# Eight-core recurrent attention with a ternary feed-forward: other steps for the weight pipeline and for layer norm

## The diff under test

The single table of slots is split in two. `sum_slots` keeps the places of the 64 sums. `Tern` gives each part of the work on the 64 tiles a step of its own: with n counted in steps from the first chunk after the sums, tile i is rounded at step 2i, signed at 2i+1, turned at 2i+2 and stored at 2i+4, and it is loaded at step 2i-2, so that two steps lie between the load's place in the queue and the rounding. The combinations of a group of four tiles stand in steps 0, 1 and 4 of an even chunk and 1, 2 and 3 of an odd one, and their stores in steps 3 and 5. A tile still takes two steps on average, four tiles a chunk, and the instructions are the same. Layer norm does one chunk's tile per chunk: statistics for c+4 in step 3 (odd c) or 4 (even c), the rest of the variance one step later in program order, and the normalization for c+3 in step 0. The store of a pair of normalized chunks moves from step 7 of odd chunks to step 7 of even ones.

```diff
--- before.py
+++ after.py
@@ -98,19 +98,58 @@
             self.ev[u] = n
 
 
-def first_ln(c, CH):
+def norm_steps(c, CH):
 
     if c == 0:
-        return 2
-    return c + 3 if c % 2 == 1 and c + 3 < CH else None
-
-
-def tern_slots(CH):
-
-    where = [(c, s) for c in range(CH) for s in ((1, 2, 3, 6, 7), (1, 2, 3, 5, 7))[c % 2]][:65]
-    c0 = where[-1][0] + 1
-    where += [(c, s) for c in range(c0, CH) for s in ((1, 2, 6, 7), (1, 5, 6, 7))[c % 2]]
-    return {w: j for j, w in enumerate(where[:134])}
+        st, rs, no = {0: 2, 3: 3, 7: 4}, {0: 2, 3: 3, 7: 4}, {1: 2, 4: 3}
+    elif c % 2 == 1:
+        st, rs, no = {3: c + 4}, {4: c + 4}, {0: c + 3}
+    else:
+        st, rs, no = {4: c + 4}, {5: c + 4}, {0: c + 3}
+    return [{s: cc for s, cc in at.items() if cc < CH} for at in (st, rs, no)]
+def sum_slots(CH):
+    where = [(c, s) for c in range(CH) for s in ((1, 2, 3, 6, 7), (1, 2, 3, 5, 7))[c % 2]]
+    return {w: j for j, w in enumerate(where[:64])}
+class Tern:
+    def __init__(self, first):
+        self.first = first
+    def _tile(self, c, s, lag):
+        n = 8 * (c - self.first) + s - lag
+        return n // 2 if n >= 0 and n % 2 == 0 and n // 2 < 64 else None
+    def rounded(self, c, s):
+        return self._tile(c, s, 0)
+    def signed(self, c, s):
+        return self._tile(c, s, 1)
+    def turned(self, c, s):
+        return self._tile(c, s, 2)
+    def loaded(self, c, s):
+        return self._tile(c, s, -2)
+    def kept(self, c, s):
+        i = self._tile(c, s, 4)
+        return i if i is not None and i % 4 != 1 else None
+    def summed(self, c, s):
+        v = c - self.first - 1
+        at = ({0: (0,), 1: (1, 2), 4: (3,)}, {1: (0, 1), 2: (2,), 3: (3,)})[c % 2]
+        return [(v, m) for m in at.get(s, ())] if 0 <= v < 16 else []
+    def sums_kept(self, c, s):
+        v = c - self.first - 1
+        return [(v, {3: 0, 5: 1}[s])] if 0 <= v < 16 and s in (3, 5) else []
 
 
 def build(T=4096):
@@ -118,7 +157,8 @@
     NT = CH // 2
     NG = 2 * CH
     dense = Dense(CH)
-    tern_at = tern_slots(CH)
+    sum_at = sum_slots(CH)
+    tern = Tern(max(c for c, _ in sum_at) + 1)
     nc = bass.Bass("TRN2", target_bir_lowering=False)
 
     dx = nc.dram_tensor("x", [T, D], F32, kind="ExternalInput")
@@ -448,13 +488,18 @@
                     e.wait_ge(q_c01, 16 * units)
                     e.wait_ge(q_c23, 16 * units)
 
-                def at_slot(j):
-                    if 1 <= j <= 64:
+                def weights(c, s):
+                    j = sum_at.get((c, s), 0)
+                    if 1 <= j:
                         load_w(j + 1)
-                    elif 66 <= j < 128:
-                        load_w(j)
-                    if 66 <= j < 130:
-                        turn_w(j - 66)
+                    i = tern.loaded(c, s)
+                    if i is not None and i >= 2:
+                        load_w(64 + i)
+                    elif i == 1:
+                        load_w(65)
+                    i = tern.turned(c, s)
+                    if i is not None:
+                        turn_w(i)
 
                 load_x(0)
                 e.dma_start(consts[:, :], dconst[:, :]).then_inc(q_const, 16)
@@ -472,12 +517,14 @@
                 load_w(1)
                 store_xn(0)
                 for c in range(CH):
-                    ln = first_ln(c, CH)
+                    turned = norm_steps(c, CH)[2]
+                    if c > 0:
+                        turned = {s + 1: cc for s, cc in turned.items()}
                     for s in range(8):
-                        if ln is not None and s in (1, 4):
-                            turn_xn(ln + s // 4)
-                            if ln + s // 4 + 1 < CH:
-                                load_x(ln + s // 4 + 1)
+                        if s in turned:
+                            turn_xn(turned[s])
+                            if turned[s] + 1 < CH:
+                                load_x(turned[s] + 1)
                         if c == 0 and s == 6:
                             store_xn(1)
                         if c == CH - 3 and s in (2, 3, 4, 5):
@@ -497,15 +544,14 @@
                                 turn_z(c + 1)
                             if s == 6 and c > 0:
                                 store_yp(c - 1)
+                            if s == 7 and 2 <= c // 2 + 1 < NT - 2:
+                                store_xn(c // 2 + 1)
                         else:
                             if s == 5 and c + 1 < CH:
                                 turn_kp(c + 1)
                             if s == 6 and c + 1 < CH:
                                 turn_z(c + 1)
-                            if s == 7 and (c + 3) // 2 < NT - 2 and c + 1 < CH:
-                                store_xn((c + 3) // 2)
-                        if (c, s) in tern_at:
-                            at_slot(tern_at[(c, s)])
+                        weights(c, s)
                         if c == CH - 2 and s == 7:
                             stored(16)
                             e.wait_ge(s_xn, CH)
@@ -633,13 +679,10 @@
                     for s in range(8):
                         if s == 4 and c + 1 < CH:
                             spread(c + 1)
-                        j = tern_at.get((c, s), 0)
-                        if j >= 71 and (j - 71) % 4 == 0 and (j - 71) // 4 < 16:
-                            store_comb((j - 71) // 4, 0, q_c01)
-                        if j >= 73 and (j - 73) % 4 == 0 and (j - 73) // 4 < 16:
-                            store_comb((j - 73) // 4, 1, q_c23)
-                        if 68 <= j < 132 and (j - 68) % 4 != 1:
-                            store_plain(j - 68)
+                        for v, b in tern.sums_kept(c, s):
+                            store_comb(v, b, (q_c01, q_c23)[b])
+                        if tern.kept(c, s) is not None:
+                            store_plain(tern.kept(c, s))
                 e.wait_ge(s_ST, NG)
                 e.wait_ge(s_st, NG)
                 e.wait_ge(s_dense, len(dense.order))
@@ -1125,12 +1168,12 @@
                                     late = u
                                 else:
                                     softplus(u)
-                        if tern_at.get((c, s), 64) < 64:
-                            sums(tern_at[(c, s)])
-                        elif 64 < tern_at.get((c, s), 64) < 129:
-                            from_int(tern_at[(c, s)] - 65)
-                        if first_ln(c, CH) is not None and s in (0, 3):
-                            rstd(first_ln(c, CH) + s // 3)
+                        if (c, s) in sum_at:
+                            sums(sum_at[(c, s)])
+                        if tern.signed(c, s) is not None:
+                            from_int(tern.signed(c, s))
+                        if s in norm_steps(c, CH)[1]:
+                            rstd(norm_steps(c, CH)[1][s])
                 evict(("wo", CH - 1, 0))
                 evict(("wo", CH - 1, 1))
 
@@ -1352,14 +1395,13 @@
                         e.tensor_tensor(o[3], t[3], o[2], ALU.subtract,
                                         saturate=False).then_inc(s_comb, 1)
 
-                def tern(c, s):
-                    j = tern_at.get((c, s), 0)
-                    if j == 64:
+                def weights(c, s):
+                    if (c, s) == (tern.first - 1, 7):
                         thresholds()
-                    if 65 <= j < 129:
-                        to_int(j - 65)
-                    if 69 <= j < 133:
-                        combine((j - 69) // 4, (j - 69) % 4)
+                    if tern.rounded(c, s) is not None:
+                        to_int(tern.rounded(c, s))
+                    for v, m in tern.summed(c, s):
+                        combine(v, m)
 
                 def diff(dst, a, b):
                     e.tensor_tensor(dst[:, :], a[:, :], b[:, :], ALU.subtract).then_inc(s_t, 1)
@@ -1399,15 +1441,15 @@
                 decay(0)
                 for c in range(CH):
                     nxt = c + 1 < CH
-                    ln = first_ln(c, CH)
+                    st_at, _, no_at = norm_steps(c, CH)
                     for s in range(8):
                         if c % 2 == 1 and s == 7 and nxt:
                             decay(c + 1)
                         (step_a, step_b, step_c, step_d)[s % 4](c, s // 4)
-                        if ln is not None and s in (0, 3):
-                            stats(ln + s // 3)
-                        elif ln is not None and s in (1, 4):
-                            norm(ln + s // 4)
+                        if s in st_at:
+                            stats(st_at[s])
+                        if s in no_at:
+                            norm(no_at[s])
                         if c % 2 == 0:
                             if s == 3 and nxt:
                                 of_k(c + 1)
@@ -1420,7 +1462,7 @@
                                 of_k(c + 1)
```

(2 more changed lines are left out.)

## The program it belongs to

```python
def _layernorm(x, axis=-1, eps=1e-5):
    m = jnp.mean(x, axis=axis, keepdims=True)
    v = jnp.var(x, axis=axis, keepdims=True)
    return (x - m) / jnp.sqrt(v + eps)

def attn(x, W_q, W_k, W_v, Wg_K, bg_K, Wg_C, bg_C, W_o):        # 16 heads of 64
    q, k, v = x @ W_q, x @ W_k, x @ W_v
    aK, aC = sigmoid(x @ Wg_K + bg_K), sigmoid(x @ Wg_C + bg_C)
    def step(carry, inp):                                        # one position
        S_K, C_QV, G = carry
        ...
        C_QV_prev = aC_t[..., None] * C_QV
        k_t_C = einsum('bhk,bhkv->bhv', k_t, C_QV_prev)
        G = aK_t[..., None] * G + k_t[..., :, None] * k_t_C[..., None, :]
        S_K = gate_outer * S_K + k_t[..., :, None] * k_t[..., None, :]
        C_QV = C_QV_prev + q_t[..., :, None] * v_t[..., None, :]
        o_t = einsum('bhk,bhkv->bhv', q_t, S_K @ C_QV - G)
        ...
    return out @ W_o

def _ternary(w):
    scale = jnp.maximum(jnp.mean(jnp.abs(w)), 1e-08)
    return jnp.clip(jnp.round(w / scale), -1.0, 1.0)

def ffn(x, W1, b1, W2, b2):                                      # W1 4096 x 1024, W2 1024 x 4096
    h = gelu(x @ _ternary(W1).T + b1)
    return h @ _ternary(W2).T + b2

xn = _layernorm(x)
y = x + attn(xn, ...) + ffn(xn, ...)
```

## Baseline

| what | us |
|---|---|
| time, median of 3 runs | 1963.99 (1955.56 to 1971.45) |
| time of the profiled execution | 1949.55 |
| its span, slowest core | 1947.7 (all cores 1935.0 to 1947.7) |
| TensorE matmuls busy | 1785.5 (92%) |
| VectorE busy | 1224.2 (63%) |
| ScalarE busy | 924.8 (47%) |
| GpSimd busy | 89.3 (5%) |
| 64 tiles rounded, first to last start | 521.0 to 1090.8 |

### Profiler output for the unedited kernel

The page is one execution under the profiler, slowest core; times in us unless marked ns, Lnnn a source line. Parts: engine busy times, 40 slices in busy tenths (PEclk is TensorE's granted clock), DMA queues, the critical chain, the costliest instruction groups (busy, mean ns, idle before and its releaser), DMA issues.

```text
span 1947.7 us, 45886 instructions; the slowest of 8 cores (1935.0 to 1947.7 us)
## 1 busy us (share of the span) xinstructions
PE 1785.5 (92%) x17232; PEld 1163.0 (60%) x17360; DVE 1224.2 (63%) x1944; ACT 924.8 (47%) x1764; POOL 89.3 (5%) x123
## 2 busy tenths in 40 slices
PE   3779999999988988988988999999999999999999
PEld 1456566656654655654655667484848484848484
DVE  1256565656676777777777664757575757565656
ACT  3346756666655655655655544060606060606060
POOL 1000000000001011111111100000000000000000
PEclk9989999999998999999999999999999999999999
DMA  9945553455276465486565573213021212020301
GB/s 169 198 120 137 152 157 110 137 153 158 77 166 161 104 177 165 113 179 155 115 165 134 153 222 115 93 38 100 32 96 36 93 38 99 33 98 33 101 31 60
DMA packets 210301, 227.62 MB, mean 117 GB/s; under 512 B 141316, under 2 KB 157860, under 8 KB 209192
## 3 DMA queue, kind: packets, MB, share of 16 engines
q1 hardware_dynamic: 198840, 196.90, 36.5%
q0 software_dynamic: 11248, 27.79, 6.5%
HBM read 157.01 MB, written 47.19 MB: 105 GB/s over the span
## 4 chain that ended last, share of the span: by engine, by line
PE 80%; ACT 6%; DMA 4%; issue 4%; another core or an unknown queue 3%; DVE 2%; SPq 1%; ACTq 0%; DVEq 0%
PE pD L702 15%; PE pD L683 11%; PE pU L968 7%; PE pU L946 7%; PE pB L968 6%; PE pB L946 5%; PE pS L968 4%; PE pD L746 4%; PE pS L946 4%; PE pT L968 3%; DMA wstage<-w 3%; PE pT L946 3%; ACT e_scr L1034 1%; PE pD L732 1%
## 5 line engine op out<-in xcount | busy, mean ns | idle before, releaser
L1034 ACT ACTIVATE e_scr<-pD 128x512 f32<-128x512 f32 x128 | 76.3, 596 | 156.7 <-PE pD L702 156.7
L1246 DVE TENSOR_TENSOR M_sb<-pU,consts_s 128x512 bf16<-128x512 f32 x128 | 82.3, 684 | 104.8 <-PE pU L804 104.8
L702 PE MATMUL pD<-wgk_sb,xn_fm 128*128 128x512 bf16 x512 | 137.8, 418 | 0.8
L702 PE MATMUL pD<-wv_sb,xn_fm 128*128 128x512 bf16 x465 | 113.0, 379 | 21.0 <-ACT V_tm L1028 16.8
L683 PE MATMUL pD<-xn_fm,wq_sb 128*128 128x256 f16 x1024 | 121.2, 275 | 10.9 <-DMA xn_fm<-xn_tm 4.9
L702 PE MATMUL pD<-wgc_sb,xn_fm 128*128 128x512 bf16 x511 | 125.0, 389 | 5.1 <-issue 2.7
L1147 ACT ACTIVATE cpx<-pU 128x512 f32<-128x512 f32 x38 | 22.7, 597 | 223.6 <-PE pU L946 216.4
L746 PE MATMUL pD<-wo_sb,attn 128*128 128x512 bf16 x495 | 114.4, 379 | 11.7 <-ACT V_tm L1028 8.7
L683 PE MATMUL pD<-xn_fm,wk_sb 128*128 128x256 f16 x1024 | 119.3, 276 | 4.0 <-DMA wk_sb<-wk 4.0
L968 PE MATMUL pB<-W2q,h_fm 128*128 128x512 fp8e4 x512 | 115.7, 379 | 0.0
L683 PEld LDWEIGHTS pD<-xn_fm,wq_sb 128*128 128x128 bf16 x1024 | 97.5, 98 | 25.5 <-issue 13.2
(11 more groups left out here) (186 smaller groups left out, 3960.8 us busy)
## 6 DMA issues: line engine op xcount, KB each, us to landing
wstage<-w SPq DMA_DIRECT2D x96, 512.0 KB, 4.7
wstage<-w SPq DMA_DIRECT2D x64, 256.0 KB, 4.1
xB_sb<-x SPq DMA_DIRECT2D x32, 512.0 KB, 4.2
y<-xB_sb SPq DMA_DIRECT2D x32, 512.0 KB, 5.0
x_sb<-x SPq DMA_DIRECT2D x31, 512.0 KB, 4.8
ypart<-out_sb SPq DMA_DIRECT2D x32, 256.0 KB, 3.1
yp_sb<-ypart SPq DMA_DIRECT2D x32, 256.0 KB, 2.7
xnpart<-xn_fm SPq DMA_DIRECT2D x14, 512.0 KB, 5.7
```

The source lines that it names most:

```text
L702: mm = e.matmul(out[:, :], xn_fm[(cc // 2) % 2][:, at:at + 128], W[n][:, D * k + 512 * h:D * k + 512 * (h + 1)], start=(kind == "v" and k ...
L1034: e.activation(e_scr[:, 512 * h:512 * (h + 1)], src[:, :], AF.Exp, scale=-1.0).then_inc(s_ev, 1)
L1246: return e.tensor_tensor(four(dst, 128), four(src[:, :], 128), mask[:, None, :].to_broadcast([128, 4, 128]), ALU.mult)
```

## Measured

The edit saved 3.0% of the run time.

The kernel with the change takes 1907.72 us (median of 4 runs, 1892.43 to 1907.93), against 1967.72 us for the kernel before in the same comparison. The ratio is 0.9696, with an interval of 0.9619 to 0.9773. That is 3% faster, about 60 us, where 46 us were forecast.

A forecast was written before the change was run, and what follows sets the result against it. TensorE was taken to bound both phases; stop and clock together 50 us, less 5 us of short waits, gave 45 us less than 1964, about 1919. It predicted 1918 us, range 1897 to 1942.

The forecast's parts named there:

- The stop ends: While the 64 tiles are prepared, TensorE's eight waits for step d's first addition, 42.9 us, nearly vanish: about 40 us.
- It comes from loads queued too late: In odd chunks VectorE idles 4.31 us for a tile queued one slot earlier, delaying step d's addition; two steps' lead removes this.
- The clock: In the stretch of tiles the clock rises from 0.95 towards 0.98; stop and clock together may reach 50 us.
- A little comes back: Step 4 of even chunks holds some 6 us of VectorE work in a row; short waits return perhaps 5 us.
- the slower way that the prediction named: Dense VectorE steps 0 and 4 plus a late load cost each of 16 chunks 4 us: 1985 us; slower, chance 0.03.
- Layer norm moves almost nothing: Layer norm in every chunk moves almost nothing, as TensorE shows no wait for it.

## Review

### Why the prediction was right, and where it missed

The main cause of the measured outcome is that TensorE no longer stops once in every odd chunk while the ternary tiles are made. It waited there for the first addition of VectorE's step d, 38.6 us in 8 stops (mean of 8 cores), because VectorE itself waited for a tile that was loaded too late, right ahead of this addition; after the change it never does. The 16 chunks in which tiles are prepared fell from 575.1 to 522.5 us. These 52.6 us cover the whole difference of the two profiled executions, 51.5 us in the mean span of the cores. The timed runs differ by 60 us, as the kernel before took 1955.56 to 1971.45 us in them and 1949.55 in the profiled one; no run took this rest apart.

**The stop ends: right.** The prediction took the stop for worth 40 us and said that it would nearly vanish. It was 38.6 us and is 0.

**It comes from loads queued too late: right in kind, and most of it.** In the kernel before, 31.7 of the 32.2 us that VectorE waited for tiles on the slowest core stood at one place, ahead of this addition. With all tile loads but the first three left out, and the old steps kept, the 16 chunks took 537.0 us, 38 less than before. With the whole change but each load queued one step ahead of its rounding instead of two, they took 544.6 us, 22 more than with the whole change. But VectorE's own work in odd chunks is a part too: where no load was waited for, seven stops of 1.45 to 1.63 us stayed, and an eighth of 4.95 us behind a tile that was still loaded, 15.4 us in all as a mean of the cores. And the total of VectorE's waits says little: in the kernel with the loads one step ahead they added up to 73.8 us on its slowest core, against 32.2 us in the kernel before, and it was still 31 us faster on the 16 chunks than the kernel before. Its longest wait, 4.40 us right ahead of the addition in an even chunk, stopped TensorE for 1.73 us, as TensorE still had work for most of it.

**The clock: right in kind, sized too small.** The prediction gave the stop and the clock together 50 us, so 10 for the clock. The difference between the 52.6 us and the 38.6 us of stops is 14 us. The trace before shows where it goes. In the 10 us ahead of one stop, its 6 us, the 4 us behind it and the next 10 (start and length of the stretch, busy times, and the granted clock as the third figure from the end):

```profile
680.00:690.00 10.00, 9.38 (x135) 5.58 (x137) 8.20 (x14) 5.67 (x12) 2.79 (x4) 1.00 0.70 157
690.00:696.00 6.00, 0.02 (x2) 0.05 (x3) 2.98 (x5) 2.08 (x3) 0.54 (x1) 0.73 1.19 226
696.00:700.00 4.00, 4.00 (x18) 1.64 (x19) 4.00 (x8) 1.64 (x2) 0.23 (x1) 0.55 1.09 385
700.00:710.00 10.00, 9.79 (x96) 5.24 (x97) 6.71 (x10) 6.10 (x10) 0.85 (x2) 1.00 0.47 135
```

and TensorE's timeline at the same place:

```profile
695.98 0.61 PE L770 MATMUL pB<-ERKn,IRZ 64*128 64x128 bf16 x8 [6.02 <-DVE sumst L1277]
...
696.93 3.20 PE L702 MATMUL pD<-wgk_sb,xn_fm 128*128 128x512 bf16 x8
...
700.18 1.89 PE L702 MATMUL pD<-wgk_sb,xn_fm 128*128 128x512 bf16 x8
```

After 6.02 us without work the clock is mostly at its lower level (0.55, where 0.50 is 1.2 of 2.4 GHz), and eight matmuls that otherwise take 1.89 us take 3.20. The 4 us at 0.55 lose 4 x 0.45 = 1.8 us. Behind all eight stops of this core, which are 3.24 to 7.81 us long, the 4 us have 0.50 to 0.62, and what they lose adds up to 14.9 us by this estimate, beside the 14.1 us that this core has left (57.0 less 42.9). The short stops of 1.45 to 1.63 us in the kernel without tile loads left the clock at 1.00, while a stop of 1.80 us with layer norm's new steps alone was followed by 4 us at 0.59, and one of 2.38 us with those of the weights alone by 0.60. So the late tiles cost twice: they lengthen the stops, and the longer stops take the clock down. The Trainium skill, "TensorE: Matmul & The Clock Gate", section "HAM oscillation — how this bites in real kernels", tells of the same pattern, work that starts cold, that is at the lower clock, after each wait for a transfer; this trace agrees, with 0.55 behind the stop and 1.00 in the stretches ahead of it and after.

**A little comes back: it did not.** The 5 us that the prediction took off for the dense steps 0 and 4 of VectorE do not show: in the kernel after, on its slowest core, TensorE's waits for VectorE in this stretch add up to 1.2 us. Where rounding, signing and combining were all moved to the even steps together, such a wait did appear, 6.6 us. That steps of their own avoid it is likely but not shown. And with the loads one step ahead, late tiles in step 4 of even chunks gave eight stops, 15.9 us (mean of 8 cores), so the slower way that the prediction named (a late load ahead of VectorE's dense steps, 4 us lost in each of the 16 chunks) is real, at half the size and in every second chunk, and the second step of lead keeps it away.

**Layer norm moves almost nothing: wrong.** The prediction argued so because TensorE showed no wait for it. Alone, the new steps for layer norm made the kernel 30 us faster (ratio 0.9844) and halved the stop, from 38.6 to 19.4 us. Without the loads of all tiles but three they gave only 7.4 us on the 16 chunks instead of 23.2, and most of that at the one stop that still stood behind a load; from the second stop to the eighth it was 1.3 us on the core compared. So nearly all of their effect is on the loads: the tile loads stand in one queue behind layer norm's transpose and its load of x, and the old places of these in step 4 of odd chunks were just ahead of the tile loads of steps 5 to 7. In the odd chunk read from the trace before, the tile's load was issued 3.4 us after the transpose and landed 7.8 us later, against a median of 4.7; how much of this is the queue's order and how much the traffic of x stays open. The two parts remove the same stop, so their gains (23.2 and 41.4 us alone) do not add; layer norm adds 11 us to the new steps for the weights (533.7 to 522.5 us). The sum did not miss these 11 us, since it took the whole stop as gone by the new steps for the weights; with those alone 7.0 us of it stayed (mean of 8 cores), and the kernel needed layer norm's share to reach zero. So the sum itself (40 for the stop, 10 for the clock, 5 taken off) is short by 4 us of clock and by 5 us that never came back, less the 1.4 us by which the stop was smaller: 52.6 instead of 45.

### What to carry to other kernels

An in-order queue shared by several pipelines couples them: look not only at who waits for a load, but at what stands ahead of it in the queue and what that waits for. Judge a wait of an engine that isn't the bottleneck by when the instruction that TensorE needs comes out of it, and not by its length or the total: of two such waits ahead of the same addition, 4.31 us cost TensorE 6.02, with a combination behind it, and 4.40 us cost 1.73, as TensorE still had work. And count a long stop of TensorE above its length, as here 38.6 us of stops cost about 53, while stops of 1.5 us left the clock as it was.

### What the hardware showed that was not expected

In the kernel after, core 4 reaches chunk 13 some 23 us later than core 7 (at 522.4 us against 499.4), though the 16 chunks behind it take the same 522.5 us on all. From 120 to 210 us the granted clock (again the third figure from the end) on core 4, and then on core 7, was:

```profile
120.00:210.00 90.00, 89.03 (x945) 55.66 (x944) 47.01 (x88) 49.63 (x97) 2.11 (x2) 0.81 0.42 121
```

```profile
120.00:210.00 90.00, 85.93 (x1023) 54.23 (x1021) 52.53 (x99) 58.32 (x114) 3.36 (x3) 1.00 0.48 129
```

Core 5 had 0.81 too, and cores 0 to 3 and 6 had 1.00. Three of the four runs had two to four cores with a mean clock of 0.976 to 0.978 and spans of 1901 to 1906 us beside 1882 to 1890 us for the others; the fourth had none and took 1892.43 us. So the median holds some 15 us of this, going by the one run without it. The Trainium skill, "TensorE: Matmul & The Clock Gate", section "Seeing it yourself", names a state of 13/16 (0.81) of the full clock, and says that it takes a whole die; here the figure agrees and the extent does not, as two cores of a die had it beside two at 1.00. In one run of the kernel before in the experiments' comparison (2234.74 us) all four cores of one die did have 0.81, as a mean of the whole run. Whether the change invites it or the chip of those runs does stays open: the profiled runs of the experiments show no such core, and none was made to look for it.
